# Routing tables and first loads moved ahead of a stage barrier, and chunked attention ordered as a pipeline with a PSUM bank of its own

## The diff under test

- `rank`, `invert` and the tables they need move from `layer1_main` into `middle`, into the lone part of the last batch, whose slots run in a new order. Their tiles lie in the attention's buffers, their PSUM bank is `psE[0]`.
- In the lone part the router's logits go ahead of the query projection, v ahead of k ahead of the gate, and the three bf16 parts of the keys are made on ACT, ACT and POOL, not all on DVE.
- Constants and chunks 0 and 1 of the linear attention are loaded by SP at the start of the lone part, into buffers kept over the barrier.
- `layer1_main` begins with four gathers. The chunk's transpose and projection get a bank `ps2`, the light steps are ordered as a pipeline over two chunks, 7 of them stand ahead of the first block and 3 behind the last.

```diff
+        ALONE = (*range(9), 10, 9, 11, "rank", 12, 15, 14, 13, "invert")
-            for slot in sorted(steps):
-                for step in steps[slot]:
+            for slot in ALONE:
+                for step in steps.get(slot, ()):
                     step(BATCHES - 1)
...
+            def early(n):
+                if alone(n):
+                    sp.wait_ge(stored, STORES)
+                    sp.wait_ge(part_stored, 2 * PARTS)
+                    for dst, name in keep["consts"]:
+                        sp.dma_start(dst, ...).then_inc(early_in, 16)
+                    for c in range(2):
+                        load_chunk(sp, scratch, chunk[c], c, early_in)
...
+            def store_last(n):
+                if alone(n):
+                    store_v(n)
+                    store_k(n)
+                    store_gate(n)
+                    store_kd(n)
...
+            def third_key(n):                       # POOL
+                if alone(n):
+                    pool.wait_ge(part_done[1], 2 * n + 2)
+                    nc.gpsimd.tensor_tensor(parts[2][:, :, :], half[:, :, :], parts[1][:, :, :],
+                                            ALU.subtract).then_inc(part_done[2], 1)
+            def first_key(n):                       # ACT
+                if alone(n):
+                    act.wait_ge(half_done, 2 * n + 2)
+                    act.wait_ge(part_stored, PARTS * (2 * n + 1))
+                    nc.scalar.activation(parts[0][:, :, :], half[:, :, :], ACT.Copy).then_inc(part_done[0], 1)
+            def second_key(n):                      # ACT
+                if alone(n):
+                    act.wait_ge(rest_done, 2 * n + 2)
+                    nc.scalar.activation(parts[1][:, :, :], half[:, :, :], ACT.Copy).then_inc(part_done[1], 1)
+                    routing.exp(act, n)
...
 def main_order():
-    steps = [(n, s) for n in range(CHUNKS) for s in range(LSTEPS)]
-    first, tail = 2 * LSTEPS, LSTEPS + 4
-    order = [("light", *step) for step in steps[:6]]
-    order.append(("rank", 0, 0))
-    order += [("light", *step) for step in steps[6:14]]
-    order.append(("invert", 0, 0))
-    order += [("light", *step) for step in steps[14:first]]
+    steps = []
+    for n in range(CHUNKS):
+        steps += [(n, 0), (n, 1)]
+        if n:
+            steps += [(n - 1, 7), (n - 1, 8)]
+        steps.append((n, 2))
+        if n:
+            steps.append((n - 1, 9))
+        steps += [(n, s) for s in range(3, 7)]
+    steps += [(CHUNKS - 1, s) for s in range(7, LSTEPS)]
+    first, tail = 7, 3
+    order = [("light", *step) for step in steps[:first]]
     rest = steps[first:]
...
             load_weights(0)
             load_weights(1)
-            load_chunk(1)
-            for e in range(2, E, 2):
+            for e in range(2, E):
+                weights_loaded(e - 2)
                 load_weights(e)
-                load_weights(e + 1)
-                weights_loaded(e - 2)
-                weights_loaded(e - 1)
-                load_chunk(e // 2 + 1)
+                if e % 2:
+                    next_chunk(e // 2 + 1)
...
             def scores(n, g):
                 s = n % 2
                 if g == 0:
-                    pe.wait_ge(chunk_in[s], CHUNK_IN * (n // 2 + 1))
-                    pe.wait_ge(o_done, n)
+                    if n >= 2:
+                        pe.wait_ge(chunk_in[s], CHUNK_IN * (n // 2))
+                    if n:
+                        pe.wait_ge(gated[(n - 1) % 2], (n - 1) // 2 + 1)
                 elif g == 1:
-                    pe.wait_ge(normT_done, n)
+                    if n:
+                        pe.wait_ge(probs_done[GROUPS - 1], n)
+                        pe.wait_ge(update_done, updates_before(n))
...
-                    mm = nc.tensor.transpose(ps1[:, k * P:(k + 1) * P], normed[:, k * P:(k + 1) * P], ident[:, :])
+                    mm = nc.tensor.transpose(ps2[:, k * P:(k + 1) * P], normed[:, k * P:(k + 1) * P], ident[:, :])
...
-                    mm = nc.tensor.matmul(ps0[:, 0:D], normT[:, k, :], wo[:, k, :], start=k == 0, stop=k == KT - 1)
+                    mm = nc.tensor.matmul(ps2[:, D:2 * D], normT[:, k, :], wo[:, k, :], start=k == 0, stop=k == KT - 1)
```

More of the change, by code:

```diff
@@ L734, with load_chunk @@
 PSLOTS = 2
+PAIRS = 2 * TOK // P
+CHUNK_LOADS = 2 * len(Q_PARTS) + 4
+NC = SEQ // CH
+def load_chunk(sp, scratch, chunk, n, landed):
+    b, t = n // NC, slice(n % NC * CH, (n % NC + 1) * CH)
+    for op, dst, parts in ((0, chunk["qst"], Q_PARTS), (1, chunk["kst"], K_PARTS)):
+        for i, part in enumerate(parts):
+            sp.dma_start(dst[i * HD:(i + 1) * HD, :, :],
+                         scratch["parts1"][b, part, KT * op:KT * (op + 1), :, t]
+                         .rearrange("k (h d) t -> d (k h) t", d=HD)).then_inc(landed, 16)
+    sp.dma_start(chunk["v"][:, :, :].rearrange("p h w -> p (h w)"), scratch["v1"][b, t, :]).then_inc(landed, 16)
+    sp.dma_start(chunk["kd"][:, :], scratch["kd"][b, t, :]).then_inc(landed, 16)
+    sp.dma_start(chunk["sg"][:, :], scratch["sg"][b, t, :]).then_inc(landed, 16)
+    sp.dma_start(chunk["qd"][:, :].rearrange("p (k n) -> p k n", k=KT),
+                 scratch["qd"][b, :, :, t].rearrange("k p n -> p k n")).then_inc(landed, 16)
 def middle(nc, io, scratch, keep):
@@ L757, in middle @@
         decay, cdec = keep["decay"], keep["cdec"]
-        ident, identb = sb("ident", [P, P]), sb("identb", [P, P], BF16)
+        put, take, expert, chunk = keep["put"], keep["take"], keep["expert"], keep["chunk"]
+        ident, identb = keep["ident"], sb("identb", [P, P], BF16)
         qst = [sb(f"qst{g}", [STACKM, HG, SEQ], BF16) for g in range(GROUPS)]
@@ L821, in middle @@
         part_stored, stored = keep["part_stored"], keep["stored"]
+        cast, rank_ps, routed, rows_done, invert_ps, put_done, early_in = (
+            sem(n) for n in ("cast", "rank_ps", "routed", "rows", "invert_ps", "put", "early_in"))
+        EARLY = 16 * (len(keep["consts"]) + 2 * CHUNK_LOADS)
         low_ps, low_done, lowT_ps, lowT_done, gate_ps, gate_done, kk_ps, kk_done, v_ps, v_done = (
@@ L1029, in first_part, with first_part_beside, first_part_last @@
                 nc.scalar.activation(parts[0][:, :, :], half[:, :, :], ACT.Copy).then_inc(part_done[0], 1)
+            def first_part_beside(n):
+                if not alone(n):
+                    first_part(n)
+            def first_part_last(n):
+                if alone(n):
+                    first_part(n)
             def second_part(n):
@@ L1035, in gap_exp @@
             def gap_exp(n):
-                routing.exp(act, n)
+                if not alone(n):
+                    routing.exp(act, n)
[5 more added lines that the diff above has]
+            def second_key(n):
+                if alone(n):
+                    act.wait_ge(rest_done, 2 * n + 2)
+                    nc.scalar.activation(parts[1][:, :, :], half[:, :, :], ACT.Copy).then_inc(part_done[1], 1)
+                    routing.exp(act, n)
             def gate(n):
@@ L1144, in decay_k, with decay_k_beside, decay_k_last @@
                                         kdec[:, :].unsqueeze(1).unsqueeze(3).to_broadcast((P, TILES, HEADS, HD)), ALU.mult).then_inc(kd_done, 1)
+            def decay_k_beside(n):
+                if not alone(n):
+                    decay_k(n)
+            def decay_k_last(n):
+                if alone(n):
+                    decay_k(n)
             def first_part(n):
+                if alone(n):
+                    return
                 dve.wait_ge(half_done, 2 * n + 2)
@@ L1170, in route_weights, with tables_for_ranks @@
             def route_weights(n):
+                if not alone(n):
+                    routing.weigh_pair(dve, n, wts)
+            def tables_for_ranks(n):
+                if alone(n):
+                    dve.wait_ge(consts_in, CONSTS)
+                    nc.vector.tensor_copy(causalb[:, :], causal[:, :]).then_inc(cast, 1)
+                    nc.vector.tensor_copy(afterb[:, :], after[:, :]).then_inc(routed, 1)
+                    nc.vector.tensor_scalar(p1[:, :], before[:, :], -1.0, float(P), ALU.mult, ALU.add).then_inc(routed, 1)
+                    nc.vector.tensor_scalar(iota[:, :], after[:, 0:B], 1.0, None, ALU.subtract).then_inc(routed, 1)
+                    dve.wait_ge(routed, 3)
+                    nc.vector.tensor_scalar(pad[:, :], iota[:, :], float(P), p1[:, 0:1], ALU.mult, ALU.add).then_inc(routed, 1)
+                    nc.vector.tensor_scalar(over[:, :], after[:, 0:T], float(P), float(P), ALU.mult,
+                                            ALU.subtract).then_inc(routed, 1)
@@ new lines, in add_picks, with rank @@
+            def add_picks(n):
+                if alone(n):
+                    dve.wait_ge(routing.step, routing.PAIR_STEPS * n + 3)
+                    nc.vector.tensor_tensor(picks[:, :, :], hot[0][:, :, :], hot[1][:, :, :], ALU.add).then_inc(cast, 1)
+            def rank(n):
```

(100 more changed lines are left out.)

216 lines of the change are left out of this document (73 added, 143 removed).

## What the kernel has to compute

```python
x = L0_attn_hidden_states
xn = _layernorm(x)
x = x + _L0_attn_ref(xn, ...) + _L0_ffn_ref(xn, ...)
xn = _layernorm(x)
x = x + _L1_attn_ref(xn, ...) + _L1_ffn_ref(xn, ...)

# _L1_attn_ref: q, k, v = silu(x @ W); chunks of 128 tokens, 16 heads of 16
def step(S, inp):
    qb, kb, vb = inp
    scores = jnp.einsum('bchd,bshd->bhcs', qb, kb) * D[None]
    o_intra = jnp.einsum('bhcs,bshd->bchd', scores, vb)
    o_inter = jnp.einsum('bchd,bhde->bche', qb, S) * q_decay[None, :, :, None]
    S_new = chunk_decay[None, :, None, None] * S + jnp.einsum('bshd,bshe->bhde', kb * k_decay[None, :, :, None], vb)
    return (S_new, o_intra + o_inter)
# then o * sigmoid(gate), an rms norm over each head, * norm_w, @ Wo

# _L1_ffn_ref: 2 of 8 experts for each of 2048 tokens, hidden width 512
rw, sel = jax.lax.top_k(softmax(x @ w_router), 2)
for e in range(8):
    out = out + combine[:, e:e+1] * ((silu(x @ w_gate[e]) * (x @ w_up[e])) @ w_down[e])
```

## The kernel as it stood

| what | us |
|---|---|
| median of 3 runs (lowest to highest) | 1193.13 (1192.87 to 1194.79) |
| span of the profiled execution | 1186.0 |
| PE busy in the span | 972.0 (82%) |
| DVE, ACT, POOL busy | 584.5, 433.3, 311.8 |
| PE busy, 720 to 800 us, by 20 us | 3.63, 8.17, 4.72, 11.10 |
| PE busy, 800 to 1150 us (350 us) | 311.6 |
| PE busy, 1150 to 1186 us | 10.26 |
| granted PE clock 740 to 780, 900 to 1000, 1150 to 1186 us (1 is full speed) | 0.50, 0.95, 0.50 |
| PE busy with light steps, 800 to 1148 us, about 13 chunks | 79.2 |

### One profiled run, no edit

How to read it: one execution, slowest core, us unless ns; L and a number is a source line. 1 busy time by engine, 2 the same in 40 slices (tenths; PEclk the granted TensorE clock), 3 DMA queues, 4 the chain that set the end, 5 groups by cost and what they waited for, 6 DMA issues and landing times. The chain is left out here.

```text
span 1186.0 us, 16176 instructions
## 1 busy us (share of the span) xinstructions
PE 972.0 (82%) x5323; PEld 623.9 (53%) x5323; DVE 584.5 (49%) x1221; ACT 433.3 (37%) x662; POOL 311.8 (26%) x217
## 2 busy tenths in 40 slices
PE   3699999999589999999998763259999888999871
PEld 2588888888112334444434552235556555665541
DVE  4556566643577785577573322533233333333335
ACT  3435354452245556647646513002222221222210
POOL 3622425153230002012002121033333333333210
PEclk9989999999679998899898877569999999999975
DMA  6713314240523222412321205994322232333352
GB/s 212 224 36 96 110 54 150 54 151 1 145 62 91 66 79 93 145 59 89 133 65 63 98 32 165 274 286 122 109 77 80 80 77 76 85 78 89 81 175 71
DMA packets 150413, 125.47 MB, mean 106 GB/s; under 512 B 63424, under 2 KB 128080, under 8 KB 150352
## 3 DMA queue, kind: packets, MB, share of 16 engines
q1 hardware_dynamic: 146608, 114.45, 32.4%
q0 software_dynamic: 3744, 10.23, 2.9%
HBM read 85.76 MB, written 38.86 MB: 105 GB/s over the span
## 5 line engine op out<-in xcount | busy, mean ns | idle before, releaser
L1075 DVE TENSOR_REDUCE b_negmax<-b_psM 128x1 f32<-128x512 f32 x256 | 163.2, 683 | 75.6 <-PE b_psM L1201 72.6
L1006 ACT ACTIVATE b_probs<-b_psE 128x512 f32<-128x512 f32 x256 | 138.8, 595 | 118.2 <-PE b_psE L1219 117.3
L1201 PE MATMUL b_psM<-b_kst,b_qst 96*128 96x512 bf16 x256 | 98.5, 432 | 27.6 <-DVE b_negmax L1075 13.7
L1219 PE MATMUL b_psE<-b_qst,b_kst 98*128 98x512 bf16 x256 | 89.8, 410 | 15.4 <-ACT b_probs L1006 10.8
L402 POOL TENSOR_TENSOR a_hh<-a_h,a_hh 128x512 fp32r<-128x512 f32 x44 | 57.7, 1312 | 145.5 <-ACT a_hh L455 145.5
L1580 POOL DMA_INDIRECT scratch_ys<-d_y,d_put x39 | 40.2, 1030 | 178.4 <-ACT d_y L1618 176.8
L1847 PE MATMUL d_psG<-d_w,d_xT 128*128 x156 | 80.7, 642 | 4.1 <-issue 3.2
L1855 PE MATMUL d_psU<-d_w,d_xT 128*128 x156 | 79.9, 638 | 0.0
L1219 PEld LDWEIGHTS b_psE<-b_qst,b_kst 98*128 98x128 bf16 x256 | 20.9, 99 | 107.4 <-ACT b_probs L1006 53.8
L1872 PE MATMUL d_psY<-d_w,d_hidden 128*128 x312 | 76.7, 390 | 0.3 <-ACT d_hidden L1612 0.3
L1228 PE MATMUL b_psV<-b_probs,b_vst 128*32 128x512 f32 x512 | 73.6, 648 | 3.2 <-ACT b_probs L1006 3.2
(11 more groups left out here) (310 smaller groups left out, 2174.7 us busy)
## 6 DMA issues: line engine op xcount, KB each, us to landing
scratch_parts<-a_part SPq DMA_DIRECT2D x12, 512.0 KB, 4.0
b_qst<-scratch_parts SPq DMA_DIRECT2D x96, 64.0 KB, 2.3
b_kst<-scratch_parts SPq DMA_DIRECT2D x96, 64.0 KB, 2.3
scratch_parts<-b_part SPq DMA_DIRECT2D x24, 256.0 KB, 3.4
d_qst<-scratch_parts SPq DMA_DIRECT2D x96, 64.0 KB, 2.7
d_kst<-scratch_parts SPq DMA_DIRECT2D x96, 64.0 KB, 2.9
a_cbc<-scratch_cT SPq DMA_DIRECT2D x16, 256.0 KB, 3.9
scratch_v<-a_v SPq DMA_DIRECT2D x4, 1024.0 KB, 4.3
```

Of the source, the lines that this page charges most:

```text
L1006: nc.scalar.activation(probs[k % PSLOTS][:, h, :], psE[h % 2][:, :], ACT.Exp, scale=float(HD) ** -0.5).then_inc(scores_used[h % 2], 1)
L1075: nc.vector.tensor_reduce(negmax[i][:, t, h:h + 1], psM[:, h % 2, :], AX_X, ALU.max, negate=True).then_inc(rows_used[h % 2], 1)
L1201: nc.tensor.matmul(psM[:, h % 2, :], qst[g][0:STACK, h, t * P:(t + 1) * P], kst[g][0:STACK, h, :], start=True, stop=True).then_inc(rows_re ...
L1219: nc.tensor.matmul(psE[h % 2][:, :], kst[g][0:STACKM, h, k * P:(k + 1) * P], qst[g][0:STACKM, h, :], start=True, stop=True).then_inc(score ...
```

## Measured

The edit saved 8.6% of the run time.

The kernel went from 1193.0 to 1090.87 us, medians of four runs each taken side by side: a ratio of 0.9137 (95% interval 0.9124 to 0.915), 102.1 us less. The profiled execution has a span of 1089.6 us.

A forecast was written before the change was run, and what follows sets the result against it. The prediction took TensorE to set the time between first block and last put. Its terms, 53 - 4 + 18 + 20 = 87 us less, gave 1106 us, 8 times in 10 between 1088 and 1126.

The forecast's parts named there:

- Stage start: From last-stage start to first expert matmul: tables, constants and two chunks leave, 13 us stays of 66; 53 us less.
- The lone part: Last batch's part before the barrier: logits ahead of query projection, key parts through ScalarE and GpSimd; about 4 us longer.
- The blocks: First expert block to last put, 339.6 us before: shorter waits and better clock against added light work; net 18 us less.
- 26 us of idle time back: Between first block and last put: next chunk's scores fill TensorE's wait for the normalised chunk; 26 us back.
- 12 us of light work added: Between first block and last put: 2.4 chunks of light work move in, about 12 us more of TensorE.
- 4 us from a clock that drops less: Between first block and last put: TensorE's clock drops less, some 4 us back.
- The end: After the last put: with three light steps left, final additions start some 10 us after it, not 30.6; 20 us less.
- The way to the other side: Shared engines and load queue stretch the lone part 40 us, late chunks stall blocks 50: 1196 us; chance of slower 0.03.

## Looking back

### Why the prediction was right, and which term was too small

The prediction was 1106 us (1088 to 1126) and the kernel took 1090.87, inside the range and near its lower end. It added up four terms: the part between the last attention output and the barrier ("the lone part"), the start of the last stage up to its first expert matmul, the stretch of the 39 expert blocks with the chunks of linear attention (their "light steps") among them, and the end behind the last put. The direction and three of the four terms held, and one, the blocks, was mis-sized.

**The main cause.** The changed kernel is faster because PE, the matmul engine, stands idle for less time and, with that, runs less at half speed. By the marks within the profiled executions the start of the last stage gave 54.9 us (the routing tables, first loads and 13 light steps no longer stand ahead of the first block), the blocks 31.7 (PE no longer waits 26.6 us there for the normalised attention chunk), the end 20.8 (11 light steps no longer stand behind the last block), and the lone part took 6.0 back. Each was undone alone. With the light steps put back in serial order (all ten of a chunk, then the next chunk) the kernel took 1142.4 us and not 1090.9, 51.5 us more; with the tables put back behind the barrier 20.8 us more, with 11 steps put back behind the last block 18.5, with 10 steps put back ahead of the first block 16.7, and with the early loads undone 15.9. These sum to 123.4 us, more than the 102.1 us of the whole. The surplus of 21.3 us is about what the serial order costs more here than it did before: it makes the blocks' stretch 53.5 us longer where 150 light steps lie among the blocks, and in the kernel before, with 126 there, that stretch was only 31.7 us longer. No run tests the chunk's own PSUM bank apart from the order, the first four gathers without the tables' move, or the new order of the key, value and gate projections.

**Stage start, predicted 53 us less.** The step was that the tables and the first loads leave the path and 13 us of light steps and first weights stay. Measured: from 66.1 to 11.2 us, 54.9 less. Right. By the runs that put each back alone, the tables are 20.2 us of it, the loads 14.9, and 10 of the 13 light steps that left this place 15.1; the prediction named these steps only by the seven that stay, though they weigh as much as the loads.

**The lone part, predicted 4 us longer.** Measured 6.0 us (59.5 to 65.5), in one execution of each. Right in direction; the size is not settled closer, as the same code took 65.5 to 69.1 us there, at granted clocks of 0.77 to 0.68. The tables themselves cost 2.1 us of it (65.5 us with them, 63.4 without, at 0.77 and 0.78) and the early loads nothing that shows (66.2 with, 66.1 without, both at 0.74). The tables ran slowly on VectorE there: see below.

**The blocks, predicted 18 us less, measured 31.7.** This is the term that was too small, and in it one item. The prediction put the wait for the normalised chunk at 32.6 us of this stretch; that figure holds to 1148 us, and between first block and last put it was 26.6. Three things were said: 26 us of idle time back, 12 us of light work added, 4 us from a clock that drops less. PE's idle time fell by 26.4 us (31.96 to 5.51 in the two stretches). The added work, counted by the 159 additional recorded matmuls at their full-speed lengths in the chain of waits, is about 11.7 us, an estimate. PE's busy time nevertheless fell from 307.6 to 302.4 us, so the clock gave some 307.6 + 11.7 - 302.4 = 16.9 us, not 4. The granted clock of that stretch went from 0.96 to 0.99. The prediction gave no working for its 4 us. A wait for the normalised chunk can leave the matmuls behind it at 1.2 GHz: four up matmuls behind one of 3.19 us took 3.14 us at a granted clock of 0.56, and not 1.77 us. That it is the waits that do it was shown by keeping the engine at work in them: with the light steps back in serial order the same 1873 matmuls were busy 321.9 us at a clock of 0.95; with 25.8 us of matmuls that nobody reads put into the waits they were busy 309.5 us at 0.99, and the kernel got 11.9 us faster though it had more to do; with 54.2 us of them, 303.9 us at 1.00; in the changed kernel, where the waits are gone, 302.4 at 0.99.

**The end, predicted 20 us less.** Measured 20.8 (47.3 to 26.5): the additions start 9.9 us after the last put, as said, and not 30.6. With 14 light steps behind the last block again, the end is 17.9 us longer and the additions start 27.8 us after the last put.

**The way to the other side,** a lone part 40 us longer and blocks that wait for late chunks for 50 us, did not happen: the lone part grew by 6.0 us, and in the blocks PE idles 5.5 us in all.

### What to carry to other kernels

A wait of the matmul engine amid dense work has two prices, its length and the half-speed matmuls behind it; with this kernel's light steps in serial order, 34.0 and 19.6 us. Before putting serial code ahead of or behind a dense stretch, look for a place inside it or beside an earlier one: 10 or 11 light steps that took 15 to 18 us alone cost 2 to 4 us of PE's busy time among the blocks, and made that stretch 0.7 to 1.3 us longer. Order light work so that its longest hop between engines (here 5.5 us from outputs to normalised chunk) lies across the next chunk's independent steps. Here the late steps also got a PSUM bank of their own; what that gave by itself was not measured.

### What the runs showed of the hardware that was not expected

Small VectorE operations in the lone part waited for GpSimd. The changed kernel's timeline of VectorE and of GpSimd:

```profile
716.63 2.41 DVE L1314 TENSOR_TENSOR b_vst<-b_counts,b_over 128x128 f32<-128x128 f32 x1
...
719.40 1.81 DVE L1320 TENSOR_TENSOR_SCAN b_ends<-b_ones,b_nblk 128x8 f32<-128x8 f32 x1
...
722.96 1.54 DVE L1335 CAST b_posi<-b_pos 128x32 int32<-128x32 f32 x1
...
728.53 8.48 DVE L1351 TENSOR_TENSOR b_probs<-b_row,b_afterb 128x1024 bf16<-128x1024 bf16 x4
```

```profile
716.50 2.40 POOL L1038 TENSOR_TENSOR b_qd<-b_half,b_qdec 128x1024 f32<-128x1024 f32 x1 [16.50 <-ACT b_half L1107]
719.04 2.14 POOL L1050 TENSOR_TENSOR b_half<-b_half,b_part 128x1024 f32<-128x1024 f32 x1
722.35 2.12 POOL L1055 TENSOR_TENSOR b_part<-b_half,b_part 128x1024 bf16<-128x1024 f32 x1 [1.17 <-ACT b_part L1125]
...
727.85 2.75 POOL L1050 TENSOR_TENSOR b_half<-b_half,b_part 128x1024 f32<-128x1024 f32 x1 [3.39 <-ACT b_part L1135]
```

In the kernel before, with GpSimd idle, the same four took 0.29, 0.17, 0.18 and 4.62 us:

```profile
755.82 0.29 DVE L1653 TENSOR_TENSOR d_above<-d_counts,d_over 128x128 f32<-128x128 f32 x1
...
756.47 0.17 DVE L1659 TENSOR_TENSOR_SCAN d_ends<-d_ones,d_nblk 128x8 f32<-128x8 f32 x1
...
758.39 0.18 DVE L1674 CAST d_posi<-d_pos 128x32 int32<-128x32 f32 x1
...
762.60 4.62 DVE L1691 TENSOR_TENSOR d_hidden<-d_row,d_afterb 128x1024 bf16<-128x1024 bf16 x4
```

After the change the first three end with, or just after, the GpSimd operation that runs beside them (719.04 against 718.90, 721.21 against 721.18, 724.50 against 724.47). The Trainium skill says of this pair ("SBUF — State Buffer", Who interferes with whom) that operations of VectorE with two inputs in SBUF contend with GpSimd's reads, that copies and casts can too, that the pair of ports that the two engines share is an exclusive lock, and, of VectorE's modes with two ports, that the one that comes second waits for the whole instruction; the trace agrees, with 2.41 us in place of 0.29 for a two-input operation and 1.54 in place of 0.18 for a cast. The tables from counts to the expert list took 12.7 us alone (755.6 to 768.4) and 21.7 beside GpSimd (716.5 to 738.2), and the last batch's decayed keys came behind them on VectorE (738.07). That is 9.0 us more for the tables, but it can be little of the 6.0 us by which the lone part grew: with the tables put back behind the barrier the lone part was only 2.1 us shorter. No run takes GpSimd's work away from beside them.

Executions of the same code differ in the clock that is granted where PE's work is thin. In the lone part the same code, with 237 matmuls, ran at 0.77, 0.74, 0.74, 0.70, 0.68 and 0.68 in six profiled executions and took 65.5, 66.2, 66.2, 68.1, 69.1 and 69.1 us. The part of the program that no edit touches ended between 672.9 and 678.6 us, which is why the parts above are told from marks within one execution.
